# Earlier group statistics, key rows by ScalarE, and 128-column weights for the attention maxima

## The chip, the cores and the metric

The kernel runs on one core of one Trainium2 chip. The metric is the device time of one execution in microseconds (us); the median of three runs is compared. Every engine of the core (TensorE, VectorE, ScalarE, GpSimd, and SyncE, which issues the transfers) works through its own list of instructions and waits for the others on semaphores.

## The reference, cut to what matters

Four layers follow each other on an activation of 2 images x 256 channels x 64 x 64. The change touches only the first one, an attention over all 4096 positions of an image, with 4 heads of 64 channels:

```python
xg = xf.reshape(b, G, c // G, t)                       # 32 groups of 8 channels, t = 4096
xn = (xg - mean(xg)) * rsqrt(var(xg) + EPS)            # group norm, then scale and bias per channel
qkv = w_qkv @ xn + b_qkv
w = softmax((q * scale).T @ (k * scale))               # 4096 x 4096 per image and head
a = w @ v
x = xf + w_proj @ a + b_proj
```

The layers after it (a convolutional attention with batch norm, a gated mixing, a normalisation by correlated channels) run the same code in both kernels.

## The kernel before

Both images stay in SBUF in the tile `X` (128 partitions, image, half of the channels, 4096 positions). The SyncE queue loads image 0 in four transfers of 1 MB (L471), then the vectors, `w_qkv` and `w_proj` (L473 to L475, semaphore `weights_loaded`), then image 1.

**Start.** GpSimd writes constants (L524 to L542), then `constant_rows`: it zeroes partitions 64 to 127 of `k_h1[0]`, `k_h1[1]` and `q_lm` (L547) and sets partitions 64 and 96 of the two `k_h1` tiles to one (L551). VectorE takes the statistics of image 0, 16 instructions of 512 columns (`channel_means`, L854), folds them (L859) and copies them (L861, L862). TensorE averages over groups with two small matmuls (L1450, L1454), ScalarE takes the root (`group_sd`, L695), VectorE makes scale and shift (L875 to L878, the first instructions that read a loaded weight). Then `prepare_first` makes queries, keys and values of head 0. VectorE waits for all three weight transfers before its first statistics instruction (L1062), TensorE before everything (L1442).

**Steady part.** 64 steps (2 images x 4 heads x 8 blocks of 512 queries). A step runs over 32 chunks of 128 keys. Per chunk TensorE makes scores (`scores`, L1580: bf16, weights in two halves of 64 columns, tile `st`), ScalarE takes the exponential of them (L682), and TensorE multiplies the chunk before last with the values (`weighted_values`, L1590: fp32, again in two halves of 64 columns, tile `pvo`). GpSimd and VectorE add up the exponentials (L600, L964).

The softmax needs a maximum for each query ahead of its step. It is taken from cheaper scores, `unit` (L1552): 16 units a step, in 8 visits of two units, put between the scores and the values of chunks 2, 6, 10, 13, 14, 18, 21 and 24. A unit takes 128 queries against 1024 keys: the contraction is over 64 partitions, and one half of the keys stands on partitions 0 to 63 (`k_h1`), the other on 64 to 127 (`k_hl`). So a unit uses the array as tiles of 64 rows. In the kernel before, these are four tiles of 64 x 64, two for the halves of the queries and two for the halves of the keys. VectorE reduces each unit out of the tile `mx` (L940), two PSUM buffers in turn. `first_units` puts the visits of step 0 into `prepare_first`. The engine order is written out by hand in these loops; there is no scheduler.

Of the kernel before, what the change touches and what calls it, by code (L numbers as in the profile page):

```python
# [12 lines left out]
ALU = mybir.AluOpType  # L13
ACT = mybir.ActivationFunctionType
# [4 lines left out]
P = 128  # L19
B, C, IMG = 2, 256, 64  # L20
HW = IMG * IMG
KT = C // P
TB = 512
# [3 lines left out]
NH, DH = 4, 64  # L27
# [29 lines left out]
SUM_AT = 4  # L57
LO_ROW = 32
PARTS = 4
CONSTS = 6  # L60

NORM_HEAD = 2
MEANS_SLOT, NORM_PE_SLOT, NORM_SD_SLOT = 9, 11, 12
# [59 lines left out]
def build(nc, x, w_qkv_t, w_proj_t, vectors, w1_t, w_out_t, mlp_t, k_norm, rel_table, w2_qk, w2_v_t, w2_exp_t, out):  # L123
    ctx = ExitStack()
    with ctx:
        def sb(name, shape, dt=F32):
            return ctx.enter_context(nc.sbuf_tensor(name, shape, dt))

        def sem(name):
            return ctx.enter_context(nc.semaphore(name))  # L130
# [4 lines left out]
        ident = sb("ident", [P, P])  # L135
        ones = sb("ones", [P, P])
# [36 lines left out]
        q_hh = early([P, RING * TB], BF16)  # L173
        q_lm = early([P, RING * TB], BF16)
# [3 lines left out]
        k_hl, k_h1 = [[k_even[n], k_odd[n]] for n in range(2)]  # L178
# [13 lines left out]
        gn = early([P, 8, KT])  # L192
# [85 lines left out]
        mx = [ctx.enter_context(nc.psum_tensor(f"mx{i}", [P, 2, TB], F32)) for i in range(2)]  # L278
# [10 lines left out]
        consts_ready = sem("consts_ready")  # L289
        ident_ready = sem("ident_ready")  # L290
        rows_ready = sem("rows_ready")
        bqk_ready = sem("bqk_ready")
        x_loaded = [[[sem(f"x{b}_{k}_{piece}_loaded") for piece in range(X_PIECES)] for k in range(KT)] for b in range(B)]
        weights_loaded = sem("weights_loaded")
        pool_chain = sem("pool_chain")
# [116 lines left out]
        def q_block(g, first=0, n=TB):  # L412
            at = g % RING * TB + first
            return slice(at, at + n)
# [18 lines left out]
        def first_units(i):  # L433
            at = (i - 3) * VISIT_UNITS
            return range(at, at + VISIT_UNITS) if 0 <= at < UNITS else ()
# [87 lines left out]
        def _(pool):  # L523
# [6 lines left out]
            pool.wait_ge(pool_chain, 3)  # L530
            pool.affine_select(out=ident[:, :], in_=ident[:, :], compare_op=ALU.not_equal, fill=1.0,
                               base=0, pattern=[[-1, P]], channel_multiplier=1).then_inc(ident_ready, 1)
            chain = 3
            for m, n in ((mean8, GROUP0), (mean32, 32)):
                blocks = m[:, :].rearrange("p (a c) -> p a c", c=n)
# [7 lines left out]

            def constant_rows():
                pool.wait_ge(consts_ready, CONSTS)
                for n, rows in enumerate((k_h1[0], k_h1[1], q_lm)):
                    pool.memset(rows[DH:P, :], 0.0).then_inc(pool_chain, 1)  # L547
                    pool.wait_ge(pool_chain, chain + n + 1)
                for n in range(2):
                    for i, row in enumerate((DH, DH + LO_ROW)):  # L550
                        pool.memset(k_h1[n][row:row + 1, :], 1.0).then_inc(rows_ready, 1)  # L551
                        pool.wait_ge(rows_ready, 2 * n + i + 1)

            def diagonals():

                pool.wait_ge(consts_ready, CONSTS)
                pool.tensor_copy(ident32[:, :], ident[:, 0:QR]).then_inc(pool1_chain, 1)
# [64 lines left out]
        def _(act):  # L622
            def attention_layer():
# [20 lines left out]
                def prepare_first():  # L644
                    act.wait_ge(bqk_ready, 1)
                    for i in range(NTB + V_LAG):
                        if i < NTB:
                            for part in range(PARTS):
                                high_part(0, i, bank[i % 2], part)
                        if i >= V_LAG:  # L650
                            copy_values(0, i - V_LAG, pvo[:, :])
# [7 lines left out]
                def max_row(g):  # L659

                    act.wait_ge(max_turned, g + 1)
                    act.activation(q_lm[DH:DH + LO_ROW + 1, q_block(g)], misc[0:LO_ROW + 1, :], ACT.Copy)\
                        .then_inc(max_row_ready, 1)
# [29 lines left out]
                def group_sd(b):  # L693
                    act.wait_ge(group_var_ready, b + 1)
                    act.activation(gn[:, 3, :], misc[:, 4:4 + KT], ACT.Sqrt, bias=eps[:, 0:1]).then_inc(sd_ready, 1)  # L695

                act.wait_ge(consts_ready, CONSTS)
                act.sem_inc(o_copied, 1)
                group_sd(0)
                prepare_first()  # L700
                act.wait_ge(rows_ready, 4)
                max_row(0)
                for hh in range(HEADS):
                    if values_first(hh):
# [122 lines left out]
        def _(dve):  # L827
            def attention_layer():
                chain = [0]
# [14 lines left out]
                def group_norm(b, stage):  # L844

                    (channel_means, variance, scale_and_shift, biases, out_bias)[stage](b)
# [75 lines left out]
                def prepare_first():  # L922
                    head_weights(0)
                    qk_biases(0)
                    value_weights(0)
                    for i in range(NTB + LAG + 1):
                        if i < NTB:
                            low_parts(0, i, bank[i % 2])
                        if i == 0:
                            v_biases(0)  # L930
                        if i == 1:
                            out_bias(0)
                        for u in first_units(i):
                            unit_max(0, u)
                    row_max(0)
                    head_weights(1)
# [122 lines left out]
                    dve.sem_inc(layer0_done, 1)  # L1059
                    dve.wait_ge(layer0_done, b + 1)  # L1060

                dve.wait_ge(weights_loaded, 16 * 3)  # L1062
                for stage in range(3):
                    group_norm(0, stage)
                prepare_first()
                for hh in range(HEADS):
# [372 lines left out]
        def _(pe):  # L1439
            def attention_layer():  # L1440
                pe.wait_ge(consts_ready, CONSTS)
                pe.wait_ge(weights_loaded, 16 * 3)  # L1442
                pe.sem_inc(pv_done, NBUF)

                def group_norm(b, stage):
                    (group_means, group_variances, biases, out_bias)[stage](b)
# [37 lines left out]
                def parts_done(n):  # L1484
                    pe.wait_ge(hi_done, n * PARTS)
                    pe.wait_ge(lo_done, n * 2)
# [10 lines left out]
                def prepare_first():  # L1497

                    qk_biases(0)
                    pe.wait_ge(head_w_ready, 1)  # L1500
                    for i in range(NTB + LAG + 1):
                        if i < NTB:
                            if i >= 2:
                                pe.wait_ge(lo_done, (i - 1) * 2)
                            for k in range(KT):
                                last = pe.matmul(bank[i % 2], w_head[:, k, 0:2 * DH],
                                                 X[:, 0, k, i * TB:(i + 1) * TB], start=(k == 0), stop=(k == KT - 1))
                            last.then_inc(qk_ready, 1)
                        if i == 0:
                            pe.wait_ge(bqk_ready, 1)  # L1510
                            v_biases(0)
                        if i == 1:
                            out_bias(0)
                        if V_LAG <= i < NTB + V_LAG:
                            if i > V_LAG:
                                pe.wait_ge(v_copied, i - V_LAG)
                            else:
                                pe.wait_ge(o_copied, 1)
                                pe.wait_ge(pair_w_ready, 1)
                            make_values(0, i - V_LAG, pvo)  # L1520
                        for u in first_units(i):
                            if u % VISIT_UNITS == 0:
                                parts_done(min(i - 1, NTB))
                            unit(0, u)
                    pe.wait_ge(v_copied, NTB)
                    turn_max(0)
# [25 lines left out]
                def unit(g, u):  # L1552

                    hh, s, key_blocks = g // NTB, u % SUBS, u // SUBS
                    pe.wait_ge(mx_free, g * UNITS + (u + 1))
                    for half in range(2):
                        for r, k_hi in enumerate((k_h1, k_hl)):
                            rows, first = slice(r * DH, (r + 1) * DH), (2 * key_blocks + r) * TB
                            last = pe.matmul(mx[u % 2][half * DH:(half + 1) * DH, r, :],  # L1559
                                             q_hh[rows, q_block(g, s * P + half * DH, DH)],  # L1560
                                             k_hi[hh % 2][rows, first:first + TB], start=True, stop=True,
                                             tile_position=(r * DH, half * DH))
                    last.then_inc(mx_ready, 1)

                def turn_max(g):
# [97 lines left out]

                for stage in range(2):
                    group_norm(0, stage)
                prepare_first()
                for hh in range(HEADS):
                    if values_first(hh):
# [296 lines left out]
```

## Time and profile before

| | |
|---|---|
| median of 3 runs | 3065.34 us (3065.12 to 3066.34) |
| the profiled execution | 3060.17 us, its span 3058.4 us |
| mean granted TensorE clock | 0.986 of 2.4 GHz |
| busy: TensorE / VectorE / GpSimd / ScalarE | 2921.1 / 2202.3 / 1790.3 / 1606.1 us |
| HBM read / written | 15.61 / 8.39 MB |

The span runs from the first to the last instruction in the records of one execution; the device time of the same execution holds 1.8 us more. The three timed runs lie some 5 us above the profiled one. A busy share says little by itself: what counts is which engine the others wait for in a stretch. PE is TensorE's matmuls, PEld its weight loads, DVE VectorE, ACT ScalarE, POOL GpSimd, SPq the SyncE queue.

### The profile page before, as it was taken

To read this page: it belongs to the slowest core of one execution; us is meant where nothing else is said; L and a number is where in the kernel's file an instruction comes from. 1 tells how busy PE (TensorE), PEld (TensorE's weight loads), DVE (VectorE), ACT (ScalarE), POOL (GpSimd) and SP (SyncE) were. 2 spreads that over 40 slices of the span, in tenths; PEclk is the share of its full clock that TensorE was granted. 3 is DMA by queue.
4 is the path that set the end of the run, shared out by engine and by line. 5 is a ranking of instruction groups with operands and counts; after the bars stand their busy time and mean duration, and the time that the engine had idled before them with its cause. 6 is when DMAs were issued, how large, how long until landed. Compare 5 with 4: busy or idle time off the path is not lost.

```text
span 3058.4 us, 65921 instructions
## 1 busy us (share of the span) xinstructions
PE 2921.1 (96%) x27966; PEld 1604.5 (52%) x27966; DVE 2202.3 (72%) x2692; ACT 1606.1 (53%) x2743; POOL 1790.3 (59%) x845
## 2 busy tenths in 40 slices
PE   5999999999999999999999999999999989999994
PEld 3455555565555555555555555555555553555454
DVE  5788888868778888588888886888777555324554
ACT  3566666656666666366666665666555513131241
POOL 3777777757677777377777776777777720000000
PEclk9999999999999999999999999999999999999997
DMA  3000000000000000000000000000000011000002
GB/s 124 1 1 1 1 1 1 1 1 1 1 1 1 1 1 1 1 1 1 1 1 1 1 1 1 1 1 1 17 12 3 1 20 25 2 2 13 0 1 110
DMA packets 6643, 28.04 MB, mean 9 GB/s; under 512 B 864, under 2 KB 2272, under 8 KB 4320
## 3 DMA queue, kind: packets, MB, share of 16 engines
q1 hardware_dynamic: 6368, 24.00, 2.5%
q8 instruction: 219, 3.59, 0.5%
q14 instruction: 56, 0.46, 0.1%
HBM read 15.61 MB, written 8.39 MB: 8 GB/s over the span
## 4 chain that ended last, share of the span: by engine, by line
PE 93%; DVE 3%; issue 1%; ACT 1%; DMA 0%; POOL 0%; SPq 0%; ACTq 0%; POOLq 0%; DVEq 0%
PE pvo L1590 31%; PE st L1580 29%; PE mx L1559 9%; PE misc L1547 3%; PE mx L1693 3%; PE mx L1857 1%; PE st L1693 1%; PE mx L1818 1%; PE st L1712 1%; PE mx L1712 1%; PE st L1609 1%; DVE arena L940 1%; PE st L1780 1%; PE misc L1600 1%; PE mx L1609 1%
## 5 line engine op out<-in xcount | busy, mean ns | idle before, releaser
L682 ACT ACTIVATE arena<-st 128x512 f32<-128x512 f32 x2048 | 1214.2, 596 | 866.4 <-PE st L1580 847.9
L600 POOL TENSOR_TENSOR arena<-arena 128x1024 f32<-128x1024 f32 x640 | 1511.9, 2362 | 84.9 <-ACT arena L682 39.7
L940 DVE TENSOR_REDUCE arena<-mx 128x1 f32<-128x1024 f32 x1024 | 1200.2, 1214 | 303.0 <-PE mx L1559 294.0
L1590 PE MATMUL pvo<-arena 128*64 128x256 f32 x8192 | 1286.4, 385 | 1.5 <-ACT arena L682 1.4
L1580 PE MATMUL st<-arena 128*64 128x512 bf16 x8192 | 1276.5, 380 | 4.9 <-ACT arena L682 4.1
L1590 PEld LDWEIGHTS pvo<-arena 128*64 128x64 f32 x8192 | 598.5, 137 | 416.7 <-issue 132.9
L1580 PEld LDWEIGHTS st<-arena 128*64 128x64 bf16 x8192 | 508.5, 110 | 357.6 <-issue 34.8
L596 POOL TENSOR_TENSOR arena<-arena 128x1024 f32<-128x1024 f32 x64 | 151.0, 2359 | 584.2 <-ACT arena L682 584.2
L1559 PE MATMUL mx<-arena 64*64 64x512 bf16 x4096 | 323.8, 390 | 12.8 <-DVE arena L940 12.8
L618 POOL IOTA arena<- 128x256 f32 x1 | 0.3, 344 | 364.7 <-DVE X L1258 364.7
L1559 PEld LDWEIGHTS mx<-arena 64*64 64x64 bf16 x4096 | 74.9, 105 | 224.4 <-issue 132.7
L964 DVE TENSOR_TENSOR arena<-arena 128x1024 f32<-128x1024 f32 x128 | 159.6, 1247 | 21.5 <-ACT arena L682 13.0
L960 DVE TENSOR_TENSOR arena<-arena 128x1024 f32<-128x1024 f32 x64 | 130.4, 2038 | 54.7 <-ACT arena L682 54.1
L978 DVE RECIPROCAL misc<-misc 128x128 f32<-128x128 f32 x128 | 113.7, 934 | 75.4 <-PE misc L1600 75.4
L1693 PE MATMUL mx<-arena 32*32 32x512 f32 x2304 | 151.6, 610 | 14.3 <-DVE arena L1115 9.5
L1693 PEld LDWEIGHTS mx<-arena 32*32 32x32 f32 x2304 | 88.7, 104 | 50.1 <-issue 17.8
L1547 PE MATMUL misc<-X,arena 128*64 128x512 f32 x448 | 108.5, 605 | 0.0
L919 DVE SCALAR_TENSOR_TENSOR arena<-misc,arena 64x512 bf16<-64x512 f32 x112 | 83.9, 749 | 12.9 <-ACT arena L631 11.1
L603 POOL TENSOR_TENSOR arena<-arena 128x512 f32<-128x512 f32 x64 | 82.7, 1293 | 5.0
L637 ACT ACTIVATE arena<-arena 64x512 bf16<-64x512 bf16 x128 | 80.4, 628 | 3.2
L1693 PE MATMUL pvo<-arena 32*32 32x512 f32 x576 | 79.9, 625 | 0.0
L1693 PE MATMUL misc<-arena 32*32 32x512 f32 x576 | 79.9, 624 | 0.0
(268 smaller groups left out, 1994.2 us busy)
## 6 DMA issues: line engine op xcount, KB each, us to landing
X<-in_x SPq DMA_DIRECT2D x8, 1024.0 KB, 12.7
out<-X SPq DMA_DIRECT2D x8, 1024.0 KB, 9.2
arena<-in_rel_table SPq DMA_DIRECT2D x8, 364.5 KB, 5.5
arena<-in_w_qkv_t SPq DMA_DIRECT2D x1, 768.0 KB, 11.9
arena<-in_w_t SPq DMA_DIRECT2D x2, 288.0 KB, 3.5
arena<-in_w_t SPq DMA_DIRECT2D x1, 384.0 KB, 3.2
arena<-in_w_t SPq DMA_DIRECT2D x2, 192.0 KB, 3.1
arena<-in_w_proj_t SPq DMA_DIRECT2D x1, 256.0 KB, 12.1
```

The source lines that it names most:

```text
L596: pool.tensor_tensor(acc_pool[:, :, :], prob[:, 0, :, :], prob[:, 1, :, :], ALU.add).then_inc(pool_sums, 2)
L600: pool.tensor_tensor(acc_pool[:, :, :], acc_pool[:, :, :], prob[:, j % NBUF, :, :], ALU.add).then_inc(pool_sums, 1)
L682: act.activation(prob[:, j % NBUF, c % 2, :], st[:, c % 2, :], ACT.Exp, scale=SCALE0).then_inc(exp_done, 1)
L940: dve.tensor_reduce(part_max[:, u % SUBS, u // SUBS:u // SUBS + 1], mx[u % 2][:, :, :].rearrange("p r n -> p (r n)"), AX.X, ALU.max).then_ ...
L960: dve.tensor_tensor(acc_dve[:, :, :], prob[:, (j - 1) % NBUF, :, :], prob[:, j % NBUF, :, :], ALU.add).then_inc(dve_sums, 2)
L964: dve.tensor_tensor(acc_dve[:, :, :], acc_dve[:, :, :], prob[:, j % NBUF, :, :], ALU.add).then_inc(dve_sums, 1)
L978: dve.reciprocal(inv[:, cols], misc[:, cols]).then_inc(inv_ready, 1)
L1547: last = pe.matmul(misc[cols, :], w_head[:, k, cols], X[:, hh // NH, k, tb * TB:(tb + 1) * TB], start=(k == 0), stop=(k == KT - 1))
L1559: last = pe.matmul(mx[u % 2][half * DH:(half + 1) * DH, r, :], q_hh[rows, q_block(g, s * P + half * DH, DH)], k_hi[hh % 2][rows, first:fir ...
L1580: last = pe.matmul(st[half * DH:(half + 1) * DH, c % 2, :], k_side[par][:, first_key:first_key + DH], q_side[:, q_block(g)], start=(k_side ...
L1590: last = pe.matmul(pvo[half * DH:(half + 1) * DH, 0:QB], v_sb[:, c, h * DH:(h + 1) * DH], prob[:, j % NBUF, c % 2, half * QB:(half + 1) * QB],
L1693: last = pe.matmul(part[to:to + QR, :], diag[n % 2][src, k, t, :], H[src, k, i * ROWS + dy:(i + 1) * ROWS + dy, dx:dx + IMG], start=(t == ...
```

## The change

Four edits, all in the first layer:

1. VectorE's wait for the weights moves from ahead of the statistics to ahead of stage 2 (scale and shift); TensorE's moves from its start to ahead of `prepare_first`.
2. The rows 64 to 127 of the two `k_h1` tiles are written by ScalarE, one activation a tile (scale 0, bias a column that holds one in partitions 64 and 96), before its wait for the group variance.
3. GpSimd makes that column out of two columns of `ident`, and of the seven fills of `constant_rows` keeps only the one of `q_lm`. `consts_ready` counts to 7 and `rows_ready` to 3.
4. `unit` issues two matmuls with weights of 128 columns (two tiles of 64 x 128) instead of four with weights of 64.

```diff
-CONSTS = 6
+CONSTS = 7
...
+            pool.wait_ge(ident_ready, 1)
+            pool.tensor_tensor(gn[:, 7, 0:1], ident[:, DH:DH + 1], ident[:, DH + LO_ROW:DH + LO_ROW + 1],
+                               ALU.add).then_inc(consts_ready, 1)
...
             def constant_rows():
                 pool.wait_ge(consts_ready, CONSTS)
-                for n, rows in enumerate((k_h1[0], k_h1[1], q_lm)):
-                    pool.memset(rows[DH:P, :], 0.0).then_inc(pool_chain, 1)
-                    pool.wait_ge(pool_chain, chain + n + 1)
-                for n in range(2):
-                    for i, row in enumerate((DH, DH + LO_ROW)):
-                        pool.memset(k_h1[n][row:row + 1, :], 1.0).then_inc(rows_ready, 1)
-                        pool.wait_ge(rows_ready, 2 * n + i + 1)
+                pool.memset(q_lm[DH:P, :], 0.0).then_inc(rows_ready, 1)
...
                 act.sem_inc(o_copied, 1)
+                one = ones[DH:P, 0:1]
+                any_row = bass.AP(one.tensor, one.offset, [list(one.ap[0]), [0, HW]])
+                for n in range(2):
+                    act.activation(k_h1[n][DH:P, :], any_row, ACT.Identity, scale=0.0,
+                                   bias=gn[DH:P, 7, 0:1]).then_inc(rows_ready, 1)
                 group_sd(0)
                 prepare_first()
-                act.wait_ge(rows_ready, 4)
+                act.wait_ge(rows_ready, 3)
...
-                dve.wait_ge(weights_loaded, 16 * 3)
                 for stage in range(3):
+                    if stage == 2:
+                        dve.wait_ge(weights_loaded, 16 * 3)
                     group_norm(0, stage)
...
                 pe.wait_ge(consts_ready, CONSTS)
-                pe.wait_ge(weights_loaded, 16 * 3)
...
-                    for half in range(2):
-                        for r, k_hi in enumerate((k_h1, k_hl)):
-                            rows, first = slice(r * DH, (r + 1) * DH), (2 * key_blocks + r) * TB
-                            last = pe.matmul(mx[u % 2][half * DH:(half + 1) * DH, r, :],
-                                             q_hh[rows, q_block(g, s * P + half * DH, DH)],
-                                             k_hi[hh % 2][rows, first:first + TB], start=True, stop=True,
-                                             tile_position=(r * DH, half * DH))
+                    for r, k_hi in enumerate((k_h1, k_hl)):
+                        rows, first = slice(r * DH, (r + 1) * DH), (2 * key_blocks + r) * TB
+                        last = pe.matmul(mx[u % 2][:, r, :], q_hh[rows, q_block(g, s * P, P)],
+                                         k_hi[hh % 2][rows, first:first + TB], start=True, stop=True,
+                                         tile_position=(r * DH, 0))
                     last.then_inc(mx_ready, 1)
...
                 for stage in range(2):
                     group_norm(0, stage)
+                pe.wait_ge(weights_loaded, 16 * 3)
                 prepare_first()
```

## Rows read from the trace of the kernel before

**Rows 1.** Chain that ended last, start of the execution: start us, length us, what.

```profile
4.17 12.13 DMA arena<-in_w_proj_t
...
26.08 0.61 DVE arena L859 x2
...
29.14 0.60 PE misc L1450 x2
...
31.26 0.27 ACT arena L695
...
31.75 0.17 DVE arena L876
```

**Rows 2.** Timeline of the start: start us, length us, engine, line, operation.

```profile
3.55 11.06 POOL L547 MEMSET arena<- 64x4096 bf16 x3
3.59 1.28 ACT L695 ACT_TABLE_LOAD   x1 [3.59 <-POOL mean L541]
14.66 14.19 POOL L551 MEMSET arena<- 1x4096 bf16 x4
16.32 9.72 DVE L854 BATCH_NORM_STATS2 arena<-X 128x6 f32<-128x512 f32 x16 [13.87 <-DMA arena<-in_w_proj_t]
26.72 2.16 DVE L861 COPY arena<-arena 128x2 f32<-128x2 f32 x1
```

**Rows 3.** Third and fourth transfer of X: time to landing; start of the fourth's issue.

```profile
DMA to landing us min/median/max: 9.2/10.3/11.3
...
2.17 0.78 SPq L471
```

**Rows 4.** Chain that ended last, one visit in the steady part.

```profile
501.16 0.43 PE pvo L1590 x4
501.59 0.43 PE st L1580 x4
502.02 0.56 PE mx L1559 x8
502.58 0.58 PE pvo L1590 x4
```

**Rows 5.** Timeline of TensorE in that visit: four matmuls, all loads, the next four.

```profile
501.95 0.41 PE L1559 MATMUL mx<-arena 64*64 64x512 bf16 x4
501.95 0.14 PEld L1559 LDWEIGHTS mx<-arena 64*64 64x64 bf16 x8 [0.41 <-DVE arena L940]
502.19 0.39 PE L1559 MATMUL mx<-arena 64*64 64x512 bf16 x4
```

**Rows 6.** Groups by shape: count, busy us and mean ns of one.

```profile
L1559 PEld LDWEIGHTS mx<-arena 64*64 64x64 bf16 x4096 | 74.9, 105 | 224.4 <-issue 132.7 <-DVE arena L940 88.1 <-ACT arena L637 2.9
L1568 PEld LDWEIGHTS misc<-arena 128*33 128x33 bf16 x256 | 19.7, 98 | 14.8 <-issue 2.8
L1580 PEld LDWEIGHTS st<-arena 128*64 128x64 bf16 x8192 | 508.5, 110 | 357.6 <-issue 34.8 <-ACT arena L682 29.4 <-ACT arena L662 1.0
L1590 PEld LDWEIGHTS pvo<-arena 128*64 128x64 f32 x8192 | 598.5, 137 | 416.7 <-issue 132.9 <-ACT arena L682 26.8 <-ACT arena L669 24.9
L1609 PEld LDWEIGHTS st<-arena 128*128 128x128 f32 x64 | 11.8, 190 | 14.9 <-issue 14.7 <-DVE X L997 0.2
L817 ACT ACTIVATE X<-X,arena 128x2048 f32<-128x2048 f32 x4 | 8.1, 2083 | 1.2 <-DVE arena L1416 1.2
```

**Rows 7.** Timeline of TensorE in a later layer, tiles of 64 x 128 in fp32.

```profile
2575.40 1.13 PE L1763 MATMUL st<-arena 64*128 64x512 f32 x4 [1.69 <-DVE arena L1221]
2576.46 1.99 PE L1768 MATMUL mx<-arena 128*128 128x512 f32 x4
2575.40 0.30 PEld L1763 LDWEIGHTS st<-arena 64*128 64x128 f32 x4 [2.17 <-DVE arena L1221]
```

**Rows 8.** Chain that ended last, first projections after the steps of image 0.

```profile
1251.47 3.63 PE st L1609 x8
1255.10 3.43 PE mx L1609 x8
```

## The prediction, made before the change was run

> **What bounds the kernel now.** I read the chain that ended last first. In a steady stretch it names nothing but TensorE lines, end to end, the visits among them [rows 4]; TensorE's busy time in the steady windows is the whole window as well. So in the 64 steps only what TensorE itself spends counts: a unit made cheaper or dearer there moves the end by exactly that, while VectorE, ScalarE and GpSimd have room. At the start it is the other way round. TensorE has nothing to do until 29.14 us; the chain goes through the landing of `w_proj` at 4.17 + 12.13 = 16.30 us, then 16 statistics instructions of VectorE, then their folding and copying, and the group norm [rows 1]. Then I read the timeline of the start for what else runs in it [rows 2], the transfers for when the data were there [rows 3], and the groups by shape for the prices [rows 6].
>
> **The statistics (edit 1).** The first statistics instruction starts at 16.32 us because of the wait for weights, which it does not read [rows 2]. What it reads lands earlier: the fourth piece of X, the last of image 0, is issued at 2.17 us and lands 11.3 us later, at 13.5 [rows 3]; the third, issued some 0.45 us before it and 9.2 us under way, at 10.9, and the first two at like distances before. One piece holds 4 of the 16 instructions. These take (26.08 - 16.30) / 16 = 0.61 us each [rows 1], 2.44 us a piece, about the distance at which the pieces land, so each piece is done when the next arrives, and the last ends at 13.5 + 2.4 = 15.9 us instead of 26.08. That is 10.1 us earlier.
>
> Next is the copy L861, two columns, 2.16 us. It ends at 28.88, just after GpSimd's fills do (14.66 + 14.19 = 28.85) [rows 2]; VectorE's other operations on two columns take 0.17 us, as L876 does [rows 1]. So it waits for GpSimd's fill. After the change GpSimd has one fill of about 4 us left (three take 11.06 [rows 2]), done near 8 us, and the copy finds it idle: 2.0 us more. Sum 12.1 us.
>
> The wait goes to ahead of the scale, whose first use of a weight, L876, ran at 31.75 [rows 1] and moves to 19.6 us. The weights are in at 16.3, so they are 3 us early there, and a little more for TensorE's new wait. What is late next is the fourth piece of X. Were the statistics not hidden behind the transfers, but all after the last piece, the gain would be 26.08 - (13.5 + 9.8) = 2.8 + 2.0 us; nothing in the rows suggests it. TensorE's first wide matmuls, which take twice the time of the later ones after its idle start, come earlier too; how long the slow stretch lasts after an earlier start I can't read off, and I allow 2 us either way.
>
> **The key rows (edits 2 and 3).** On GpSimd 11.06 + 14.19 us of fills become one of about 4, plus one 128 x 1 addition; nobody waits for the queue until the first exponentials, so alone this is worth nothing beyond the copy's 2.0 us. On ScalarE two activations of 4096 columns are added. The nearest row is 2048 columns in 2083 ns [rows 6]: at twice that at most, 4.2 us each, 8.4 us. ScalarE is idle from 4.9 us on (end of its table load [rows 2]) until the group root, which ran at 31.26 [rows 1] and moves to 19.2. So the rows end near 13.3, 5.9 us ahead of it. A second table load of 1.28 us, if the new first function asks for another table than the root, fits as well, since the table is loaded ahead of the wait, at 3.59 us, 27 us before the root [rows 2]. Behind the two activations on ScalarE stand only the root and `prepare_first`. If that cover were gone, 8.4 us would come on top.
>
> **The maxima (edit 4).** A visit costs 0.56 us in the chain and makes the values after it 0.58 instead of 0.43 [rows 4]: 0.71 us. Streaming alone is two units of 512 columns at 2.4 GHz, 0.427 us, because all tiles of a unit stream side by side: the second four matmuls start 0.24 us after the first [rows 5]. The rest, 0.28 us, is the price of going into the 64-row tiles and out again, when the next weight load is not made ahead as elsewhere, but starts with the first matmul [rows 5]. At another such border the first eight matmuls take 0.20 us more than the next eight [rows 8], with fp32 weights of 128 columns. A load's length by columns: fp32 from 137 to 190 ns for 64 more, 0.83 ns a column; bf16 from 98 to 110 for 31 more, 0.39 [rows 6]. So 128 fp32 columns are 0.107 us of the 0.20, and the bare border is about 0.10. Check: 2 x 0.10 + 64 bf16 columns (0.027) + 64 fp32 columns (0.053) = 0.28.
>
> After the change the streaming stays 0.427 and both borders stay. A pair of 64 x 128 tiles does stream side by side: four fp32 matmuls of 512 columns (0.427 each by [rows 8]) take 2576.46 - 2575.40 = 1.06 us, that is two rounds of 0.427 and 0.20 for the border [rows 7]. The fp32 load after the visit is the same. Two terms change. The first is the exposed load, now 128 bf16 columns wide, which no row shows. Upper bound: it grows with the columns, 0.027 to 0.053 us, +0.027 a visit, x 512 visits = +13.7 us. Lower bound: the shortest bf16 load, 33 columns in 98 ns against 105 [rows 6], if the 128 columns go in side by side in four parts: -0.007 a visit, -3.6 us (by the slope -0.012, -6 us). The second is the number of instructions: eight loads of 0.105 take 0.14 in all [rows 5], so 0.035 lies between the first and last start, 0.027 of it the load itself, and 0.01 the stagger of four. With half the instructions up to 0.01 a visit goes, 0 to -5 us.
>
> Between ends of the load, +13.7 and -6 us, I take one near the lower: no longer than today, -0.01 us a visit with the stagger, -5 us. The slope in bf16 comes from loads in narrow column tiles and from fp32; a load of the full width in bf16 is of a kind that the trace does not have, and a record of 98 to 110 ns follows the columns weakly.
>
> The Trainium skill bears on this. In "TensorE: Matmul & The Clock Gate", section "Weight-path perf modes", a weight load of 128 columns that is not fp32 is read in four parts at once (nominally a quarter of the time, measured about half); "TensorEngine Tiling (Array Packing)", section "Restrictions", says that column tiling switches this off. By these, today's loads are without it and the new ones would have it. No row here shows such a load; with the measured half the load would be as long as today's, with the nominal quarter 13 ns shorter. The same tiling page, section "Key Properties", says that a change of tiling mode drains the engine; the 0.10 us of each border agrees.
>
> **Sum.** -12.1 (statistics and copy) + 0 (key rows) - 5 (maxima) = -17 us. The profiled execution would take 3060.2 - 17 = 3043; the median lies 5.2 us above it, and 3065.3 - 17 = 3048 us is what I give, 0.56% less.
>
> **The rivals.** What a measurement of this kernel can tell from no change is about 0.2%, 6.1 us.
>
> *Wide load read column by column.* +13.7 and 0 to -5 us for the maxima, so the start's gain is given back in 512 small pieces: 3065.3 - 12.1 + 8.7 to 13.7 = 3062 to 3067 us, no difference. For it: the fp32 loads do grow so [rows 6]. Against: only what the new shape may do. I give it 0.33; it is nearly as good as mine.
>
> *Loads of the second unit no longer made ahead (slower).* A half of the array's rows now holds one tile over all columns, where it held two. If the second unit's load can't be placed while the first streams, each visit pays 0.053 more, with a border's 0.10 at worst 0.15: 512 x 0.053 = 27 us, to 79 us, on top of +13.7. 3094 to 3146 us. It decides from (12.1 + 6.1) / 512 = 0.036 us a visit on. Against: the four loads of the later layer take 0.30 us [rows 7], while each takes 0.18; the second pair starts 0.11 us after the first, in the middle of the first's streaming. So it is made ahead there, in the same tile shape. Chance 0.08. That the pair wouldn't stream side by side (+219 us) is shut out by [rows 7]; 0.01.
>
> *The start does not move.* If another wait took the weights' place (ScalarE's 8.4 us in the way of the root, or statistics that crowd behind the last piece), the gain would be 3 to 5 us instead of 12.1: 3055 to 3057 us with my maxima, and 3069 to 3074 with the rival's. The margins of 3 to 6 us above speak against it. Chance 0.06.
>
> **How the numbers follow.** My case, 0.52: start -12.1 with 2 either way, maxima 0 to -11, so 3040 to 3055. Wide load column by column, 0.33: 3062 to 3067. Slower by the loads, 0.09. Start unmoved, 0.06, shared out over the three. The range 3041 to 3067 takes in the first two, about 0.85. Mine alone is 3040 to 3055. Faster by over 0.2% 0.57, within it 0.33, slower 0.10.
>
> **What would show it.** Statistics instructions in four groups from about 6 us, the last ending near 16; the copy L861 in about 0.2 us; the first matmul near 17 instead of 29.1; two activations of some 4 us on ScalarE ended by 14. In the steady part the line of the maxima in the chain at 0.55 us or less for four matmuls and the values after it at 0.58, with loads of 98 to 105 ns; with 130 ns loads and 0.58 in the chain the rival holds. A second pair of loads that starts only with the second unit's matmuls would be the slower one. The prediction is wrong if the visit's cost moves by over 0.02 us either way, as 512 of them stand in the chain.

## The result, and the profile after

The changed kernel takes 3038.99 us (median of 4 runs, 3037.24 to 3039.17) against 3065.23 (also 4 runs: the three of the forecast and a fourth of 3059.95): ratio 0.9916, 95% interval 0.9904 to 0.9928, so 0.84% faster. Forecast were 3048 us and a range of 3041 to 3067. The direction was right, the time lies 2 us below the range. The profiled execution takes 3039.17 us (span 3037.4), that is 21.0 us less than the profiled execution of before. Three executions in what follows took 7621.64 us (kernel before), 14674.67 us (120 columns) and 16805.91 us (no gaps) and stand in no comparison.

| | before | after |
|---|---|---|
| profiled execution, its span | 3060.17, 3058.4 us | 3039.17, 3037.4 us |
| TensorE instructions | 27966 | 25918 |
| mean granted clock | 0.986 | 0.987 |

The chain that ended last, start of the kernel after (start us, length us, what). It answers to [rows 1].

```profile
0.81 5.09 DMA X<-in_x
...
5.92 4.94 DVE arena L856 x8
...
10.95 4.96 DVE arena L856 x8
...
15.93 0.61 DVE arena L861 x2
...
16.56 0.18 DVE arena L863
...
16.99 0.60 PE misc L1452 x2
...
20.37 3.54 PE misc L1467 x16
23.91 3.62 PE st L1508 x4
27.54 1.50 PE misc L1474 x8
29.04 3.62 PE st L1508 x4
```

The statistics begin when the first piece of X lands and end at 15.93 us, and the copy behind them takes 0.18 instead of 2.16 us [rows 2]. The first matmul stands at 16.99 instead of 29.14 us: 12.15 us earlier. By the first scores of step 0 the lead has shrunk to 10.4 us. The same chain, kernel before and then kernel after:

```profile
83.06 2.98 PE st L1580 x12
```

```profile
72.69 2.98 PE st L1580 x11
```

What was lost is in the last lines of the long fence: the second group of wide matmuls takes 3.62 us, at half pace, where in the kernel before only the first group did. That is not so in every execution. In a later profiled one of the changed kernel ("The changed kernel again", below) the second group takes 1.96 us (3.76 here, in the same view) and the first scores stand at 71.03, so the start is worth 10.4 to 12.0 us.

GpSimd, ScalarE in the timeline of the start, kernel after: one fill, two activations, a second table load ahead of the root.

```profile
3.83 3.93 POOL L549 MEMSET arena<- 64x4608 bf16 x1
...
5.18 7.30 ACT L699 ACTIVATE arena<-ones,arena 64x4096 bf16<-64x4096 f32 x2
...
12.49 1.28 ACT L692 ACT_TABLE_LOAD   x1
```

One visit in the steady part, kernel after, from the chain; it answers to [rows 4].

```profile
481.92 0.43 PE st L1580 x4
482.35 0.54 PE mx L1560 x4
482.89 0.58 PE pvo L1590 x4
```

The maxima stand at 0.54 instead of 0.56 us, the values behind them unchanged at 0.58. The load of the maxima by shape, and the loads of one visit in the timeline, which answer to [rows 5, 6]:

```profile
L1560 PEld LDWEIGHTS mx<-arena 64*128 64x128 bf16 x2048 | 59.2, 94 | 224.2 <-issue 168.2 <-DVE arena L942 52.4 <-ACT arena L634 2.9
```

```profile
502.57 0.11 PEld L1560 LDWEIGHTS mx<-arena 64*128 64x128 bf16 x4 [0.41 <-issue]
```

A load of 128 columns takes 94 ns, less than one of 64 (105) and less than one of 33 (98). Between first and last start lie 0.11 - 0.094 = 0.016 us, where it was 0.14 - 0.105 = 0.035. In the records of one visit the loads of the second unit start 0.015 us behind those of the first, where it was 0.028; so the load itself exposes about 0.013 us less, and four instructions fewer give the remaining 0.006. From its first matmul to the first one behind it a visit takes 0.536 instead of 0.556 us, with 0.002 more ahead of it: 0.018 less.

The same place in two steps that follow each other, from the chain, kernel before and then kernel after:

```profile
1185.05 0.43 PE misc L1600 x4
1220.74 0.43 PE misc L1600 x4
```

```profile
1168.74 0.43 PE misc L1600 x4
1204.30 0.43 PE misc L1600 x4
```

A step takes 35.69 us before and 35.55 after (from first scores to first scores), 0.14 less, which is 8 visits at 0.018. Only the last seven distances are shorter, 35.45 and 35.29. The 504 visits in the steps make 8.9 us.

10.4 and 8.9 are 19.3 of the 21.0 us between the two profiled executions. Most of the rest, 1.6 us, is lost by the kernel before in a single step, the 20th: behind the bias matmuls of image 1 its granted clock is at half for a while, and in the changed kernel's execution it is not (stretch, TensorE busy, clock; kernel before):

```profile
811.00:814.00 3.00, 3.00 (x22) 0.61 0.00 0
814.00:817.00 3.00, 3.00 (x26) 0.82 0.00 0
```

The next section has more on this dip.

### The profile page after: what moved, and what is told of

Same layout as the page of the kernel before. It is cut to its first block, busy times and chain, and to the rows that moved or that the text cites. A ratio compares the mean times of both kernels' runs of the same rounds, so it can differ in the third digit from the quotient of the medians.

```text
span 3037.4 us, 61696 instructions
## 1 busy us (share of the span) xinstructions
PE 2912.1 (96%) x25918; PEld 1591.2 (52%) x25918; DVE 2204.0 (73%) x2692; ACT 1614.7 (53%) x2746; POOL 1770.2 (58%) x840
## 4 chain that ended last, share of the span: by engine, by line
PE 93%; DVE 3%; issue 1%; ACT 1%; POOL 0%; DMA 0%; ACTq 0%; POOLq 0%; DVEq 0%
PE pvo L1590 31%; PE st L1580 29%; PE mx L1560 9%; PE misc L1549 3%; PE mx L1694 3%; PE mx L1858 1%; PE st L1694 1%; PE mx L1819 1%; PE st L1713 1%; PE mx L1713 1%; PE st L1609 1%; DVE arena L942 1%; PE st L1781 1%; PE misc L1600 1%; PE mx L1609 1%
## 5 line engine op out<-in xcount | busy, mean ns | idle before, releaser
L1560 PE MATMUL mx<-arena 64*128 64x512 bf16 x2048 | 312.7, 382 | 12.9 <-DVE arena L942 12.9
L1560 PEld LDWEIGHTS mx<-arena 64*128 64x128 bf16 x2048 | 59.2, 94 | 224.2 <-issue 168.2
## 6 DMA issues: line engine op xcount, KB each, us to landing
arena<-in_w_qkv_t SPq DMA_DIRECT2D x1, 768.0 KB, 11.9
arena<-in_w_proj_t SPq DMA_DIRECT2D x1, 256.0 KB, 12.1
```

Source lines behind the costliest of these rows:

```text
L1560: last = pe.matmul(mx[u % 2][:, r, :], q_hh[rows, q_block(g, s * P, P)], k_hi[hh % 2][rows, first:first + TB], start=True, stop=True, tile ...
```

## The experiments

Each stands beside new runs of the kernel before on the same chip. Only the wide weights, only the moved waits, only the key rows and the kernel before again shared 26 such runs (median 3061.39). The changed kernel again, 120 columns, visits behind the values and the first run with TensorE kept busy shared 13 (3060.99), the other four 6 (3060.51).

**The kernel before again.** No edit.

> The kernel before, unchanged, to see where the 5 us lie between its profiled execution (3060.2) and its timed runs (3065.3). Theory A: the kernel before ends at one of two times, near 3060 or near 3065.5, from one execution to the next, and the profile happened to fall on the short one; then some runs here give 3060 and the spans show it. Theory B: the difference belongs to the chip or to the time of the measurement; then all runs here agree within 1 us. If the profiled execution is a long one, the stage in which 5 us more appear is read from the chain; the prediction's sum was made against the short one.

Ten runs: 3061.31 us (3059.65 to 3062.89); the 26 of before 3059.72 to 3064.75. There are not two times but a spread of 5 us. The three runs at 3065.1 to 3066.3, to which the forecast was carried over, lie above all of them. Part of the spread has a place. Granted clock around the bias matmuls of image 1, in this execution (columns: stretch, length, TensorE busy, clock, transfers):

```profile
808.00:811.00 3.00, 3.00 (x28) 0.93 0.00 0
811.00:814.00 3.00, 3.00 (x18) 0.50 0.00 0
814.00:817.00 3.00, 3.00 (x16) 0.50 0.00 0
817.00:820.00 3.00, 3.00 (x28) 0.93 0.02 5
```

and the timeline of TensorE there:

```profile
809.97 1.32 PE L1472 MATMUL misc<-arena 128*128 128x1 f32 x8
811.22 1.07 PE L1580 MATMUL st<-arena 128*64 128x512 bf16 x4
812.22 1.07 PE L1559 MATMUL mx<-arena 64*64 64x512 bf16 x8
```

Behind 24 matmuls on one column, 3 us of them, the clock falls from 2.4 to 1.2 GHz and the scores take 1.07 us instead of 0.60. The mean clock from 800 to 850 us is 0.93, so half pace lasted about 7 us and cost 3.4. In the first profiled execution of the kernel before the mean is 0.97: about 3.4 us at half pace, 1.7 lost. That is the difference between the two executions (3061.44 and 3060.17) and 0.4 us more. In the profiled execution of the changed kernel the same place keeps the full clock:

```profile
795.00:798.00 3.00, 3.00 (x29) 1.00 0.00 0
798.00:801.00 3.00, 3.00 (x27) 1.00 0.00 0
```

The clock on record goes with the time in the other runs too. Of 54 executions of the kernel before with a clock on record, 46 have 0.986 and took 3059.4 to 3063.0 us; the 8 with 0.985 or 0.984 took 3062.7 to 3064.8. For the three runs of the forecast neither clock nor chip is on record.

**Only the wide weights of the maxima.**

```diff
-                    for half in range(2):
-                        for r, k_hi in enumerate((k_h1, k_hl)):
...
+                    for r, k_hi in enumerate((k_h1, k_hl)):
```

> Only the 128-column weights of the maxima. My theory after the result: each of the 512 visits takes 0.54 instead of 0.56 us in the chain, so the steps shorten by 10 to 11 us and nothing else moves: 10.5 us less than the kernel before in the same state. Rival: the wide weights are worth more than the profile shows (the whole 26 us less the start's 10, that is 16 us).

3049.02 us, ratio 0.9969 (0.9955 to 0.9983), 9.5 us by the ratio, 12.4 by the medians. The two differ because one of the five runs took 3058.44 us, at a clock of 0.984 where the others have 0.987. Its steps are 35.55 us apart, as in the changed kernel, its start is that of before (first scores at 82.66 us, against 83.06 and 82.92). So the 8.9 us of the steps are there, a little less than the 10.5 expected, and the rival's 16 are not. What the medians show beyond them, 3.5 us, is about what the dip of the clock shown above is worth, 1.6 to 3.4 us, which this profiled execution doesn't have; for the other runs that isn't shown.

**Only the moved waits.**

```diff
-                dve.wait_ge(weights_loaded, 16 * 3)
                 for stage in range(3):
+                    if stage == 2:
+                        dve.wait_ge(weights_loaded, 16 * 3)
...
-                pe.wait_ge(weights_loaded, 16 * 3)
...
+                pe.wait_ge(weights_loaded, 16 * 3)
                 prepare_first()
```

> Only the moved waits; GpSimd's seven fills stay. The statistics end at 15.9 us instead of 26.1. The copy of two columns behind them then meets GpSimd's fills. If it waits only for the fill under way (fills end at 18.2, 21.7, 25.2 and 28.9), it takes some 1.6 us, the group norm runs 10.7 us earlier, and with 1.8 us lost again to slow first matmuls the kernel is 8 to 11 us faster. If it waits until the whole row of fills is over, it ends at 28.9 as before and the kernel is not faster at all.

3054.11 us, ratio 0.9976 (0.9966 to 0.9986), 7.3 us less, and the first scores stand at 75.76 us instead of 83.06. The timeline of the start shows why not 10:

```profile
14.68 10.63 POOL L551 MEMSET arena<- 1x4096 bf16 x3
16.64 1.56 DVE L861 COPY arena<-arena 128x2 f32<-128x2 f32 x1
18.24 3.53 DVE L862 COPY arena<-arena 128x2 f32<-128x2 f32 x1
```

The first copy waits until 18.2, the end of the fill under way; then the next fill starts, and the second copy waits it out, until 21.8. Each copy waits for one fill. So the first theory was right for one copy and missed that there are two: 10.1 + 0.6 - 3.4 = 7.3.

**Only the key rows.** `constant_rows` keeps the fill of `q_lm`, ScalarE writes the key rows, the column comes from GpSimd, as in the change's edits 2 and 3.

> Only the key rows by ScalarE and the column from GpSimd. The copy behind the statistics takes 0.2 instead of 2.2 us, the rest of the start is as before: 2.0 us less. Rival: the slow first matmuls swallow or add up to 2 us, 0 to 4 us less. Nothing in the steps.

3059.43 us against 3061.39, 2.0 us less, but the ratio 0.9995 (0.9986 to 1.0005) holds no difference too, so the time alone settles nothing. The chain does: the first averaging matmul stands at 27.13 instead of 29.14 us. Worth 2.0 alone, the edit is worth more in the company of the moved waits, where it frees 1.4 + 3.4 us of two copies.

**The changed kernel again.** No edit.

> The changed kernel as it is, beside new runs of the kernel before. Theory A: the forecast missed because the three timed runs of before that it was carried over to (3065.3) lie at the high end of what that kernel does; 26 runs of it since then have a median of 3061.4. The two profiled executions differ by 21.0 us, so here the changed kernel is near 3040 and the difference 21 us, 0.69%. Theory B: the change is worth 26 us and the profiles show too little; then the difference here is again 25 or more.

3037.29 us against 3060.99, ratio 0.9922 (0.9906 to 0.9939), 23.7 us. That lies between the theories' 21 and 25 or more. The trace has a place for it: this profiled execution (span 3035.5) and that of the kernel before again (3059.7) lie 24.2 us apart, 11.9 in the start, 8.9 in the steps and 3.2 in the dip of the clock, which is absent here as well. So the first theory was right that the 3065.3 was high, and wrong that the change is worth 21: its profiled execution had a slow second group of wide matmuls, and the one of before the shorter dip. Whether the change keeps the dip away or it is chance isn't shown: all four profiled executions with the old weights have it, and of those of the changed kernel and its variants the ones with 120 columns and with later visits have it too.

**Weights of 120 columns.**

```diff
+                    n = P if g == 0 else 120
...
-                        last = pe.matmul(mx[u % 2][:, r, :], q_hh[rows, q_block(g, s * P, P)],
+                        last = pe.matmul(mx[u % 2][0:n, r, :], q_hh[rows, q_block(g, s * P, n)],
```

> The changed kernel, but from step 1 on the weights of the maxima are 120 columns wide, in the same tiles of 64 x 128 (left out: the maxima of the last 8 of each 128 queries, which keep older values). Theory A: the load of 128 columns is short (94 ns, second pair 15 ns behind the first) only because at full width the columns go in side by side; 120 columns are read one after another at 0.39 to 0.42 ns each, a load takes 125 to 130 ns and starts the stream 0.05 us late, the visit costs 0.57 to 0.58 us in the chain instead of 0.54, and 504 visits make 15 to 19 us more. Theory B: the visit got cheaper through half the number of instructions or because the tiles are no longer split by columns, whatever the width; then 120 columns cost the same as 128 or 2 ns less, and the time stays.

3058.30 us (median of nine runs), 21.0 us more than the changed kernel. The loads, and a visit in the chain:

```profile
L1561 PEld LDWEIGHTS mx<-arena 64*120 64x120 bf16 x2016 | 93.4, 128 | 218.5 <-issue 177.0 <-DVE arena L942 38.7 <-ACT arena L634 2.9
```

```profile
504.39 0.57 PE mx L1561 x4
504.96 0.58 PE pvo L1591 x4
```

Eight columns fewer make a load 34 ns longer (128 against 94 ns) and the visit 0.03 us. So it is the full width that is read fast; the number of instructions is the same in both. The steps are 35.83 us apart instead of 35.55, which over 504 visits is 17.3 us, as theory A had it; most of the rest is again the dip of the clock, which this profiled execution has (0.97 from 800 to 850 us) and the changed kernel's don't. About these 17 us, and a little more for the last 8 columns, is what the wide load would have cost beyond the changed kernel if it were read column by column.

**Visits behind the values.**

```diff
                         scores(g, c)
-                        if c != 2 * PROJ_SLOT + 1:
-                            visit(c)
...
                         if c >= 2:
                             weighted_values(g, c - 2)
+                        if c != 2 * PROJ_SLOT + 1:
+                            visit(c)
```

> The changed kernel with each visit (but the one at chunk 13) put behind the values instead of between scores and values. The border behind a visit then exposes the load of the next scores, 64 bf16 columns (0.027 us), instead of that of the values, 64 fp32 columns (0.053). Theory A: a border costs 0.10 us and the first load behind it, so seven of eight visits get 0.026 us cheaper: 448 x 0.026 = 11.7 us less than the changed kernel. Rival: the exponentials come later behind a visit or VectorE gets the maxima 0.43 us later and holds TensorE up; then nothing or a loss of some us.

3044.64 us, 7.3 us more than the changed kernel. The rival held, at one place, the start of each step: the steps are 35.69 us apart instead of 35.55. From the chain:

```profile
503.34 0.46 ACT arena L679
...
503.84 0.39 ACT arena L666
...
504.28 0.65 PE pvo L1590 x4
504.93 0.54 PE mx L1560 x4
505.47 0.55 PE st L1580 x4
```

TensorE waits for ScalarE's exponential and then its copy of the last output (L666), which the visit at chunk 2 had hidden. The scores behind the visit, on the other hand, take 0.55 where the values take 0.58, as expected.

**The same, with the visit at chunk 2 left in its place.**

```diff
                         scores(g, c)
+                        if c == min(VISITS):
+                            visit(c)
...
+                        if c not in (min(VISITS), 2 * PROJ_SLOT + 1):
+                            visit(c)
```

> As the kernel with the later visits, but the visit at chunk 2 stays ahead of the values: there it covers the wait for ScalarE's copy of the last output, which stood open at the start of each step in that kernel. Theory A: six of eight visits get 0.026 us cheaper and the copy is covered again: 6 x 64 x 0.026 = 10 us less than the changed kernel, near 3027. Rival: the later maxima cost VectorE or ScalarE something elsewhere in the step too, and the kernel stays slower than the changed one.

3026.37 us, ratio to before 0.9886 (0.9869 to 0.9904), 10.9 us less than the changed kernel in its second measurement; 10 were expected. The agreement is partly luck. The steps are 35.38 us apart instead of 35.55, as expected, but the last seven 34.68 instead of 35.29, which nobody forecast, and together the steps give some 14 us. In the profiled execution 3.2 of them go in the dip of the clock and 3.3 in the layers behind the attention, where the clock is at half for some 6 us more than in the changed kernel's. Why the last steps gain so much is open.

**TensorE kept busy in the start.** `keep_warm(n)` makes n matmuls of the identity on itself, 128 columns in bf16, into a free bank.

```diff
-                for stage in range(2):
-                    group_norm(0, stage)
+                for k in range(KT):
+                    for piece in range(X_PIECES):
+                        pe.wait_ge(x_loaded[0][k][piece], 16)
+                        keep_warm(36)
+                group_norm(0, 0)
+                keep_warm(12)
+                group_norm(0, 1)
+                keep_warm(22)
```

> The changed kernel with 178 extra matmuls of 128 columns on the identity, paced by the landings of image 0, so that TensorE is busy from 6 us on and not idle until 17. Theory A: the first matmuls run at half pace (3.54 us for 16 small ones, 3.62 for four wide ones, twice) because TensorE was idle, and the records of the granted clock show nothing of it: then these take 1.8 and 1.7 us and the steps start 6 to 7 us earlier, for 6 us less in all. Theory B: the half pace comes from something else in the start (transfers of image 1 until 26 us); then nothing is gained, and up to 1 us lost to the extra matmuls.

3036.58 us (3032.86 to 3039.54), no clear gain, and neither theory was right as written. The granted clock in this execution:

```profile
14.00:16.00 2.00, 1.46 (x27) 1.00 1.10 405
16.00:18.00 2.00, 1.07 (x14) 1.00 1.01 417
18.00:20.00 2.00, 1.88 (x23) 0.73 1.02 426
20.00:22.00 2.00, 2.00 (x13) 0.50 1.00 418
```

It falls to 1.2 GHz from 19 us on, after two stretches in which TensorE stood idle a quarter and a half of the time, and the wide matmuls take 3.62 us again.

**The same without gaps.** `keep_warm(24)` more behind the last piece, 15 and 30 between the stages instead of 12 and 22.

> The changed kernel with 213 extra matmuls on the identity, enough to leave no gap between 6 and 20 us. In the run with 178, the granted clock rose near 8 us, TensorE then stood idle for 2.5 of the 3 us before 18, and the clock was 0.50 from 19 to 32 us, so the wide matmuls ran at half pace all the same. Theory A: without the gap the clock stays up through the start: the first 16 small matmuls take 1.8 instead of 3.5 us, two groups of four wide ones 1.72 instead of 3.62, the steps start 6 to 7 us earlier. Theory B: matmuls on one column (the biases) let the clock fall by themselves, busy or not: then the group of small ones is fast but at least the later wide ones are slow, 2 to 4 us gained at most.

3034.07 us (median of three runs), 3.2 us less than the changed kernel by the medians; its profiled execution, 3034.04, is 3.2 and 5.1 us shorter than the two of that kernel. From the chain of the start (the extra lines move L1452, L1467 and L1508 to L1456, L1471 and L1512):

```profile
17.71 0.19 PE misc L1456 x2
...
20.87 1.74 PE misc L1471 x16
22.61 1.84 PE st L1512 x4
```

Small and wide matmuls run at full pace, the second wide group too, so the half pace did come from the idle start; theory B falls. The steps begin at 67.83 us instead of 72.69 or 71.03, 3.2 to 4.9 us earlier, not 6 to 7. Part of what is missing are the extra matmuls, which delay the first averaging by 0.7 us (17.71 against 16.99), and the second wide group, which in the changed kernel is not slow in every execution.

**Both.** The last two edits together.

> Both of the edits above on the changed kernel. They touch different stretches, so their gains add: 10 + 6 us less than the changed kernel, near 3021. If either fails alone, only the other shows here.

3021.41 us, ratio 0.9869 (0.9852 to 0.9887): 39 us less than the kernel before beside it, and 16 less than the changed one in its second measurement. The two gains of 10.9 and 3.2 add, with 2 us on top that lie within the spread of the runs.

**Wide weights for the scores too.**

```diff
-                        for half in range(2):
-                            first_key = c * P + half * DH
-                            last = pe.matmul(st[half * DH:(half + 1) * DH, c % 2, :],
-                                             k_side[par][:, first_key:first_key + DH], q_side[:, q_block(g)],
...
+                        last = pe.matmul(st[:, c % 2, :], k_side[par][:, c * P:(c + 1) * P], q_side[:, q_block(g)],
...
```

> The changed kernel with 128-column weights in the scores as well (one whole-array matmul in place of two column halves), the values still in halves. Theory A: what a border costs is 0.10 us and the exposed load whenever the shape of the tiles changes, and now it changes twice a chunk: in the 1536 chunks without a visit (0.10 + 0.053) + (0.10 + 0.013) = 0.27 us more, in the 512 others 0.11 more, 460 us in all, near 3500. Theory B: the border belongs to the change in the number of rows (64 to 128) alone; a change in columns costs nothing, the loads are shorter, and the time stays near 3037.

3485.82 us (one run, 448 us more than the changed kernel). The chain:

```profile
501.28 0.54 PE st L1578 x2
501.81 0.58 PE pvo L1587 x4
502.40 0.54 PE st L1578 x2
502.94 0.58 PE pvo L1587 x4
```

Every chunk now takes 1.12 us instead of 0.865. The loads are as short as can be (97 ns), and it does not help, since all scores and all values stand behind a change of the tiles' shape. The sum that was made ahead gave 460 us (its terms, added without rounding, 466). Theory B falls: a change in columns alone is a border too. The Trainium skill, "TensorEngine Tiling (Array Packing)", section "Key Properties", says that a change of tiling mode drains the engine. The trace agrees: 0.54 and 0.58 us are the 0.427 of streaming, a border of 0.10, and 0.013 and 0.053 for the load that can't be made ahead.

## Why the prediction was wrong

The forecast was 3048.3 us and 3039.0 were measured, so it was 9.3 too high. Read from the profiled executions, 5.2 and 0.2 of it are the base, 3.9 the maxima and 1.6 a dip of the clock, and the start was put 1.7 too low; that is 9.2.

**The base.** The step that put the time outside the range was the last one of the sum: "the median lies 5.2 us above it, and 3065.3 - 17 = 3048 us". Against its own execution the sum gave 3043 us, and the profiled execution of the changed kernel takes 3039.2. The 5.2 us were taken for a fixed distance between profiled and timed runs. They are spread: four groups of later runs of the kernel before, 54 in all, have medians of 3060.5 to 3061.4 us, and the median of the changed kernel lies 0.2 below its profiled execution. Part of the spread is the dip of the clock at the bias matmuls, 1.7 us in one profiled execution of the kernel before and 3.4 in another; why the first three runs took 5 us more is open, and it wasn't seen again.

**The maxima.** The term was given as -5 us and measured -8.9, inside its own 0 to -11. This is the second step that failed, by its size. The mis-sized part is the load: its lower bound, "the shortest bf16 load, 33 columns in 98 ns", was no bound. At full width it takes 94 ns and exposes 0.013 us less than before; with the stagger's 0.006, and 0.002 more at the border, that is 0.018 us a visit, where 0.01 was taken for both. That both borders stay, that the pair of tiles streams side by side and that the second unit's loads are made ahead was right. The choice between the ends, which the rows left open, was the right one: the rival ("wide load read column by column") is what 120 columns show, 128 ns. The Trainium skill, "TensorE: Matmul & The Clock Gate", section "Weight-path perf modes", gives the fast load to 128 columns that are not fp32; it puts the gain at four times in theory, for fp8, and at about two times as measured. The trace is nearer to four times, for bf16: the second unit's loads start 0.028 us behind the first's at 64 columns and 0.052 at 120, so by an estimate from these 128 columns read one by one would need 0.055, and they need 0.015.

**The clock.** The sum had no term for it. It was there to be read in the execution of before: 1.6 us are lost in one step, behind the bias matmuls of image 1, and the changed kernel's two profiled executions don't lose them.

**The start.** -12.1 us, measured -12.15 at the first matmul and -10.4 at the first step (-12.0 in the later execution). The statistics ended at 15.93 (15.9 forecast) and the copy took 0.18. The two microseconds given for the slow first matmuls were needed, on the losing side. The mechanism of the copy, "it waits for GpSimd's fill", was right, and sharper than written: it waits for the one fill under way.

**The key rows.** Nothing on the path, as forecast. The rows end at 12.5 us (13.3 forecast), the second table load lies ahead of the root, and it was loaded 5 us before it was needed.

**The chances.** Forecast were 0.57 for faster. The case named as mine took place, with its two main terms at -10.4 and -8.9; together they make 3046 from the median used, inside the range. The 5 us of the base put the time outside. The visit changed by 0.018 us, just short of the 0.02 that was named as the sign of a wrong prediction. Two bounds were added wrongly, and neither matters here: the named case goes down to 3040, the range only to 3041, and the unmoved start with the rival's maxima goes up to 3076 (3065.3 - 3 + 13.7), not 3074.

## What to carry to other kernels

Where TensorE sets the time, price a matmul by what it exposes at the borders between tile shapes, not by its busy time: here a border costs 0.10 us and the first load behind it, 512 times two. Make that first load a full 128 columns of bf16 if the shape changes anyway, and put the cheapest load behind the border; but don't change shape for the sake of the load. Before a forecast is carried over from one profiled execution to a median, ask how far the runs of the same kernel lie apart: here as far as a quarter of the effect. And before a term is taken from the difference of two executions, follow it step by step: here 1.6 us of the difference fell in a single step, where the clock dipped, and the cheaper visits don't explain them.

## What the runs showed of the hardware that was not expected

A bf16 load of 128 columns (94 ns in tiles of 64 rows, 97 over the whole array) is shorter than one of 33, 64 or 120 columns (98, 105 to 110, 128 ns). VectorE's copy of two columns waited for GpSimd's fill under way and no longer, and the next copy for the next fill (1.56 and 3.53 us). At the start of an execution the profile's row of the granted clock shows 1.00 while the matmuls run at half pace: four wide ones at 24 us take 3.62 us, later 1.72. Behind 24 matmuls on one column, 3 us of them, the granted clock fell to 1.2 GHz, for 3.4 us in one execution of the kernel before and 6.8 in another, in a stretch where TensorE was never idle. In the changed kernel's two profiled executions, with the same matmuls, it stayed at 2.4 GHz there. No run here takes these matmuls away, so that they are the cause is argued, not shown.
